# Attention of a two-layer decoder: masked per-head copies in the natural layout, float32 second scores in pairs of row groups

**Profiler page.** The page is one execution under the profiler, slowest core; times in us unless marked ns, Lnnn a source line. Parts: engine busy times, 40 slices in busy tenths (PEclk is TensorE's granted clock), DMA queues, the critical chain, the costliest instruction groups (busy, mean ns, idle before and its releaser), DMA issues. The chain is left out here.

```text
span 3534.7 us, 83306 instructions
## 1 busy us (share of the span) xinstructions
PE 2854.2 (81%) x29872; PEld 1912.7 (54%) x29874; DVE 1809.0 (51%) x5047; ACT 1775.1 (50%) x3101; POOL 922.8 (26%) x1133
## 2 busy tenths in 40 slices
PE   7999998999998843475566499999969999997343
PEld 4666665677776633343334256666636666665332
DVE  3466664555555772054445366666534444444622
ACT  2344443455553339543333167767726565664261
POOL 1011111111112420167777544444410000000004
PEclk6799998899996875588888699999959898997556
DMA  2000000000001100133333300000000000002113
GB/s 70 2 1 0 0 0 22 7 6 5 5 2 49 38 24 1 40 58 63 54 63 54 64 2 1 0 0 0 1 22 5 6 7 5 6 4 78 33 30 91
DMA packets 119353, 81.28 MB, mean 23 GB/s; under 512 B 31531, under 2 KB 107571, under 8 KB 118963
## 3 DMA queue, kind: packets, MB, share of 16 engines
q1 hardware_dynamic: 93811, 58.47, 5.7%
q0 software_dynamic: 25344, 20.01, 4.3%
HBM read 51.08 MB, written 31.57 MB: 23 GB/s over the span
## 5 line engine op out<-in xcount | busy, mean ns | idle before, releaser
L407 DVE TENSOR_REDUCE A_row_max<-A_ps_s 128x4 bf16<-128x512 f32 (+1 forms) x1024 | 597.9, 584 | 951.8 <-PE A_ps_s L547 883.1
L295 ACT ACTIVATE A_probs<-A_ps_st 128x512 f32<-128x512 f32 (+1 forms) x1024 | 610.0, 596 | 909.0 <-PE A_ps_st L509 903.6
L525 PE MATMUL A_ps_o<-A_probs,A_v_ones 128*32 128x128 f32 (+1 forms) x8192 | 456.7, 295 | 8.5 <-issue 7.4
L505 PEld LDWEIGHTS A_ps_st<-minus_identb,A_row_max 128*128 128x128 bf16 (+1 forms) x4096 | 360.0, 115 | 134.7 <-issue 71.2
L509 PE MATMUL A_ps_st<-A_q_parts,A_k_parts 32*128 32x128 f16 (+1 forms) x4096 | 429.7, 226 | 0.0
L505 PE MATMUL A_ps_st<-minus_identb,A_row_max 128*128 128x128 bf16 (+1 forms) x4096 | 416.4, 227 | 12.3 <-issue 12.3
L262 POOL TENSOR_TENSOR A_rstd<-A_var_eps,minus_half 128x1 f32<-128x1 f32 x256 | 149.0, 582 | 975.6 <-DVE A_var_eps L469 974.8
L547 PE MATMUL A_ps_s<-A_k_parts,A_q_parts 32*128 32x128 f16 (+1 forms) x4096 | 372.7, 212 | 3.5 <-DVE A_k_parts L451 1.6
L547 PEld LDWEIGHTS A_ps_s<-A_k_parts,A_q_parts 32*128 32x128 f16 x4096 | 213.5, 95 | 206.6 <-issue 173.3
L509 PEld LDWEIGHTS A_ps_st<-A_q_parts,A_k_parts 32*128 32x128 f16 (+1 forms) x4096 | 256.3, 105 | 103.6 <-issue 14.2
L1523 POOL DMA_INDIRECT acc<-M_experts_res,M_experts_to_now x144 | 234.7, 1630 | 133.9 <-issue 81.6
(11 more groups left out here) (237 smaller groups left out, 5267.7 us busy)
## 6 DMA issues: line engine op xcount, KB each, us to landing
table<-M_h SPq DMA_DIRECT2D x32, 256.0 KB, 2.4
A_cT<-in_ctxT SPq DMA_DIRECT2D x32, 154.0 KB, 2.2
acc<-x SPq DMA_DIRECT2D x4, 1024.0 KB, 4.5
M_experts_w_in<-in_M_wg SPq DMA_DIRECT2D x16, 256.0 KB, 2.7
M_experts_w_in<-in_M_wu SPq DMA_DIRECT2D x16, 256.0 KB, 3.0
M_experts_w_out<-in_M_wd SPq DMA_DIRECT2D x16, 256.0 KB, 3.8
acc<-x SPq DMA_DIRECT2D x1, 4096.0 KB, 14.1
M_experts_rows<-table,M_experts_from_now POOLq DMA_INDIRECT x144, 2.6
```

Source lines behind the costliest of these rows:

```text
L295: nc.scalar.activation(probs[0:nk, j, :], ps_st[0:nk, j % 2, :], ACT.Exp, scale=scale).then_inc(exp_done, 1)
L407: nc.vector.tensor_reduce(row_max[:, j, :], ps_s[:, j % 2, 0:4 * nk].rearrange("p (g k) -> p g k", g=4), AX.X, ALU.max).then_inc(max_done, 1)
L505: mm(bank[:, g * P:(g + 1) * P], row_max[:, j, g:g + 1].to_broadcast([P, nk]), c.minus_identb[:], start=first, stop=False, skip_group_chec ...
L525: ins = mm(ps_o[32 * g:32 * g + VW, j * P:(j + 1) * P], v_ones[0:nk, par, r, 4 * j + g, :], probs[0:nk, j, g * P:(g + 1) * P], start=True, ...
```

**Timings so far.**

- median of 3 executions: 3527.0 us (3479.24 to 3531.88)
- span of the profiled execution: 3534.7 us
- TensorE busy in the span: 2854.2 us (81%)
- VectorE, ScalarE, GpSimd busy: 1809.0, 1775.1, 922.8 us
- stages by the exponentials' windows: A0 to about 570 us, A1 to 1095, A2 2030 to 2590, A3 2590 to 3240
- A0, 200 to 250 us: TensorE busy 49.82 us, clock 1.00, 25 exponentials (units)
- A2, 2250 to 2300 us: TensorE busy 49.76 us, clock 1.00, 25 exponentials

**Reference program.**

```python
x = x + L0_attn(layernorm(x))                  # A0: biases, no mask
x = x + L0_xattn(layernorm(x), ctx, ctx)       # A1: 77 context rows per batch, biases
x = x + L0_ffn(layernorm(x))                   # M0: 16 experts that choose tokens
x = x + L1_attn(layernorm(x))                  # A2: rotary positions, causal mask
x = x + L1_xattn(layernorm(x), ctx, ctx)       # A3: relative bias per head
x = x + L1_ffn(layernorm(x))                   # M1: 8 experts, top 2, capacity 80

# each attention, per batch and head (HD = 8):
scores = q @ k.T * scale (+ bias, + causal mask)
out = softmax(scores) @ v                      # then all heads @ Wo (+ bo)
```

**Change tried.** The attention is rewritten; the mixtures of experts are as before. One cycle now handles one batch (four units), in a fixed order, and eight cycles make a loop body.

- The `spread` products are gone. GpSimd multiplies q and k (float32, natural layout) by 0/1 masks of one head out of four (`of_head`), giving `q_by_head` in float32 and `k_by_head` in float16, each with its four heads side by side; q is also cut to float16 (`q_hi`).
- The first scores of a unit are one product over 32 rows, `q_hi` x `k_by_head`, 4 x nk columns wide. The second scores are one float32 product over 32 rows, `k_all` x `q_by_head`, 512 columns wide; units are issued in pairs (0, 1) and (2, 3), whose rows lie in different groups of 32. The low halves of q and k are no longer made.
- First scores and projections share a ring of two banks (`ps_r`); second scores have four banks.
- Values of two units are added into one bank region with the heads of two units in one 32-row group, so that a batch has 256 columns of raw output and two transposes instead of 512 and four.
- The causal mask goes into the first scores by a product with minus identity on TensorE instead of a ScalarE copy. Half of A3's bias placing goes to VectorE. The normalization goes to GpSimd, except in A2. In A0 to A3, `wv` and `wo` are permuted to the new order of heads on the host.

In the diff below most removed lines are left out; they are the functions shown above.

```diff
@@ -26,17 +26,15 @@
 GB = 4
 NG = B // GB
 NU = 4 * B
-VW = 32
 NEG = -1e30
...
 CH = 16
-BODY = 32
-LN_AT = 0
-T_AT = 12
-Q_AT, K_AT, V_AT = 14, 16, 18
-QS_AT, KS_AT = 20, 24
-LAG_S = 28
+CYCLES = 8
+AGGR_AT, HT_AT, K_AT, Q_AT, V_AT = 1, 6, 7, 8, 9
+S01_AT, S23_AT, ST_AT, END_AT, BO_AT = 10, 11, 12, 13, 14
+SLOT = [4 * (2 * reg + i) + g for reg in range(2) for g in range(4) for i in range(2)]
...
-        q_parts = sb("q_parts", [P, 2, 4, GB * P], F16)
-        k_parts = sb("k_parts", [P, 2, 4, cols], F16)
...
+        q_all = sb("q_all", [P, GB * P], F32)
+        k_all = sb("k_all", [P, 2, cols], F32)
+        q_hi = sb("q_hi", [P, 2, GB * P], F16)
+        q_by_head = sb("q_by_head", [P, 2, GB, 4, P], F32)
+        k_by_head = sb("k_by_head", [P, 2, GB, 4, nk], F16)
...
-        ps_s = a.ps(f"{name}_ps_s", [P, 2, 512])
-        ps_st = a.ps(f"{name}_ps_st", [P, 2, 512])
-        ps_a = a.ps(f"{name}_ps_a", [P, 2, 512])
+        maskb = sb("maskb", [P, P], BF16) if causal else None
+
+        ps_r = a.ps(f"{name}_ps_r", [P, 2, 512])
+        ps_st = a.ps(f"{name}_ps_st", [P, 4, 512])
         ps_o = a.ps(f"{name}_ps_o", [P, 512])
...
+        def normalize(eng, i, k):
+            due, g, par = grp(i, k, HT_AT - 1)
+            if due and valid(g, NG):
+                eng.wait_ge(rstd_done, g + 1)
+                if not isinstance(g, int) or g >= 1:
+                    eng.wait_ge(hT_made, g)
+                if pool_norm:
+                    over = lambda t: t.rearrange("p (r d) -> p r d", d=1).to_broadcast([P, GB, D])
+                    nc.gpsimd.tensor_tensor(h[:], c.x[:, bass.ds(GB * g, GB), :], over(mean_var[:, GB * par:GB * par + GB, 0]),
+                                            ALU.subtract).then_inc(h_centred, 1)
+                    eng.wait_ge(h_centred, g + 1)
+                    nc.gpsimd.tensor_tensor(h[:], h[:], over(rstd[:, par, :]), ALU.mult).then_inc(h_done, GB)
...
+                def keep(i, k, j):
+                    n = 4 * seq(i, k, ST_AT) + j
+                    if causal and valid(n, NU):
+                        pool.wait_ge(exp_done, n + 1)
+                        pool.sem_inc(kept_from, 1)
+                        both = probs[:, j, :].rearrange("p (g t) -> p g t", g=4)
+                        nc.gpsimd.affine_select(both, both, [[0, 4], [1, P]], ALU.is_ge, 0.0, base=0,
+                                                channel_multiplier=-1).then_inc(kept_done, 1)
+                def cut_q(i, k):
+                    due, g, par = grp(i, k, Q_AT + 1)
+                    if due and valid(g, NG):
+                        pool.wait_ge(q_done, g + 1)
+                        pool.sem_inc(q_from, 1)
+                        nc.gpsimd.tensor_copy(q_hi[:, par, :], q_all[:]).then_inc(q_hi_done, 1)
+                def part_q(i, k, late, heads):
+                    due, g, par = grp(i, k, Q_AT + late)
+                    if due and valid(g, NG):
+                        for e in heads:
+                            nc.gpsimd.tensor_scalar(q_by_head[:, par, :, e, :], q_all[:].rearrange("p (r t) -> p r t", r=GB),
+                                                    c.of_head[:, e:e + 1], None, ALU.mult).then_inc(q_by_head_done, 1)
                 def body(i):
+                    for k in range(CYCLES):
+                        if biased and valid(b := seq(i, k, BO_AT), B):
+                            pool.wait_ge(x_done, b + 1)
+                            nc.gpsimd.tensor_tensor(blk(c.x, b), blk(c.x, b), w["bo"][:], ALU.add).then_inc(bo_done, 1)
+                        if pool_norm:
+                            normalize(pool, i, k)
                         if rope:
+                            due, g, par = grp(i, k, K_AT + 1)
+                            if due and valid(g, NG):
+                                pool.wait_ge(k_turned, 2 * g + 2)
+                                nc.gpsimd.tensor_tensor(k_all[:, par, :], k_all[:, par, :], rope_b[:, 0], ALU.add).then_inc(k_done, 1)
+                            due, g, par = grp(i, k, Q_AT + 1)
+                            if due and valid(g, NG):
+                                pool.wait_ge(q_turned, 2 * g + 2)
+                                nc.gpsimd.tensor_tensor(q_all[:], q_all[:], rope_b[:, 1], ALU.add).then_inc(q_done, 1)
+                        due, g, par = grp(i, k, K_AT + 1)
+                        if due and valid(g, NG):
+                            pool.wait_ge(k_done, g + 1)
+                            pool.sem_inc(k_from, 1)
+                            for e in range(4):
+                                if e:
+                                    keep(i, k, e - 1)
+                                nc.gpsimd.tensor_scalar(k_by_head[:, par, :, e, :],
+                                                        k_all[:, par, :].rearrange("p (r t) -> p r t", r=GB),
+                                                        c.of_head[:, e:e + 1], None, ALU.mult).then_inc(k_by_head_done, 1)
+                            keep(i, k, 3)
+                        else:
+                            keep(i, k, 0)
+                            cut_q(i, k)
+                            part_q(i, k, 2, (1,))
+                            keep(i, k, 1)
+                            part_q(i, k, 1, (0,))
+                            part_q(i, k, 2, (2,))
+                            part_q(i, k, 3, (3,))
+                            keep(i, k, 2)
+                            keep(i, k, 3)
+                        due, g, par = grp(i, k, GB)
+                        if due and valid(g, NG):
+                            pool.wait_ge(var_done, g + 1)
+                            nc.gpsimd.tensor_tensor(rstd[:, par, :], var_eps[:, par, :], c.minus_half[:],
+                                                    ALU.pow).then_inc(rstd_done, 1)
...
+                def exponent(i, k, j):
+                    n = 4 * seq(i, k, ST_AT) + j
+                    if valid(n, NU):
+                        act.wait_ge(st_made, n + 1)
+                        nc.scalar.activation(probs[0:nk, j, :], ps_st[0:nk, j, :], ACT.Exp, scale=scale).then_inc(exp_done, 1)
...
+                        exponent(i, k, 0)
+                        exponent(i, k, 1)
+                        exponent(i, k, 2)
+                        if valid(b := seq(i, k, END_AT), B):
+                            act.wait_ge(outT_made, b + 1)
+                            nc.scalar.activation(outT[:], ps_c[:, 256:384], ACT.Copy).then_inc(outT_done, 1)
+                        exponent(i, k, 3)
+                        if rel and valid(b := seq(i, k, S23_AT), B):
+                            place_bias(act, 4 * b + 2, 2, 1)
+                            place_bias(act, 4 * b + 3, 3, 1)
+                        if valid(b := seq(i, k, ST_AT), B):
+                            act.wait_ge(pv_made, b + 1)
+                            nc.scalar.activation(outT_raw[:], ps_o[:, 0:2 * P], ACT.Copy).then_inc(raw_done, 1)
...
+                def row_maxima(n, j, bank):
+                    if valid(n, NU):
+                        dve.wait_ge(s_made, n + 1)
+                        nc.vector.tensor_reduce(row_max[:, j, :], ps_r[:, bank, 0:4 * nk].rearrange("p (g k) -> p g k", g=4),
+                                                AX.X, ALU.max).then_inc(max_done, 1)
...
+                        b = seq(i, k, S23_AT)
+                        row_maxima(4 * b + 2, 4 * ((k - S23_AT) % 2) + 2, turn_bank(k, 2))
+                        e = seq(i, k, END_AT)
+                        if valid(e, B):
+                            dve.wait_ge(tok_made, e + 1)
+                            tok = ps_c[:, 0:2 * P].rearrange("p (s z) -> p s z", s=8)
+                            nc.vector.reciprocal(recip[:].rearrange("p (s i) -> p s i", i=2), tok[:, :, HD:2 * HD + 2:HD + 1]
+                                                 ).then_inc(recip_done, 1)
+                        if valid(s := seq(i, k, 0), B):
+                            nc.vector.bn_stats(stats[:, k, :], blk(c.x, s)).then_inc(stats_done, 1)
+                        if valid(e, B):
+                            dve.wait_ge(recip_done, e + 1)
+                            tok = ps_c[:, 0:2 * P].rearrange("p (s z) -> p s z", s=8)[:, :, 0:2 * HD + 2].rearrange(
+                                "p s (i v) -> p s i v", i=2)[:, :, :, 0:HD]
+                            by = recip[:].rearrange("p (s i v) -> p s i v", i=2, v=1).to_broadcast([P, 8, 2, HD])
+                            nc.vector.tensor_tensor(out_tok[:].rearrange("p (s i v) -> p s i v", i=2, v=HD), tok, by,
                                                     ALU.mult).then_inc(tok_done, 1)
+                        row_maxima(4 * b + 3, 4 * ((k - S23_AT) % 2) + 3, turn_bank(k, 3))
+                        if rel and valid(b, B):
+                            place_bias(dve, 4 * b, 0, 0)
+                            place_bias(dve, 4 * b + 1, 1, 0)
+                        f = seq(i, k, S01_AT)
```

(179 more changed lines are left out.)

553 lines of the change are left out of this document (156 added, 397 removed).

**Forecast.** TensorE was taken to bound the four attention stages. The terms -64 (first two stages), +20 (causal stage) and -80 (last stage) sum to about -125 us, giving 3400 us, between 3210 and 3650.

**Effect.** Slower: a run takes 11.2% more time than it did.

The changed kernel takes 3933.5 us (median of 4 executions, 3902 to 4050) against 3529.4 us before (4 executions, 3479 to 3551). The ratio is 1.112, with a 95% interval of 1.097 to 1.126: it is slower by 11%, and lies outside the forecast range. The ratio counts only those executions that are within 1.5% of the fastest of their kernel. The profiled execution has a span of 3900.5 us, 366 us more than the one before.

A forecast was written before the change was run, and what follows sets the result against it.

The forecast's parts named there:

- 80 us off for A3: Last attention stage: clock at 0.86, half of bias placing moves from ScalarE to VectorE; steadier feeding gives back about 80 us.
- The overlap of the pairs: Second scores: paired float32 products on different array rows partly overlap, so the pairs come to 1.7 to 2.6 us a batch.
- The rival that it named as strongest: Second scores: paired products don't overlap, 3.4 us instead of about 2.1 in 256 batches, some +330 us, near 3690; no separate chance.
- The gain in the first two stages: First two attention stages: -1.6 + 0.8 + 0.1 to 0.3 of new waits, about -0.5 us a batch, 64 us for 128 batches.
- The causal stage, A2: Causal stage: mask product on TensorE, 4 x 0.22 us, and masked copies between GpSimd's selects make values wait: +20 us.
- the 0.86 that the forecast names: Last attention stage before the change: it waits and drops to 0.86 of the clock.
- The forecast's 2285 us for the four stages: All four attention stages before the change: said to fill about 2285 of 3535 us.

**Why the prediction was wrong.**

The forecast was 3400 us; the measured time is 3933 us against 3529 us before.

**Main cause, and the step that failed: in A3, the last attention stage, two copies stand too late in VectorE's list, and the wait that they make also keeps TensorE at half clock.** The forecast took 80 us off for A3: half of its bias placing moves to VectorE, and TensorE is fed more steadily. It named A3's lower clock as what could be regained, but gave no sum for the 80 us, and the term had the wrong sign. The stage grew from 620 to 960 us, 340 of the 366 us between the two profiled executions. The two copies of a batch stood behind a row maximum, a reciprocal, statistics, a division and another row maximum, so TensorE waited 2.28 us for them in each batch, and its clock was 0.51 over the stage. With these copies alone moved ahead of the first of those maxima the stage took 470 us, at clock 1.00 and 7.2 us a batch instead of 15.2, and the kernel 3464 us instead of 3933 (the fastest executions 3399 and 3902). Of the 8.0 us a batch that the move gave back, 2.3 us were the wait; the other 5.7 us were busy time at the lower clock (678.76 us for 211 exponentials is 12.87 us a batch, against 7.21). On the same chip the kernel before took 3514 us, so the forecast 3400 us was not quite reached even then. A like wait put into A1, the cross-attention of the first layer, took that stage from 6.67 to 13.9 us a batch at clock 0.51, in one execution. The traces also show the moment: in A3 the clock had come up to 1.00 at 2789 us, TensorE waited from 2792.5 to 2794.8 us, and from 2796 us on the clock was at half again.

The Trainium skill, "TensorE: Matmul & The Clock Gate", section "A second HAM failure mode: psum-queue depth-cycling", says of a matmul kernel that cycles through PSUM banks that TensorE idles briefly between groups, so frequently that its clock swings between half and full speed and the kernel loses throughput by it. The traces agree for brief waits that recur, though here other engines make them: in the causal stage A2 the clock stood at 1.00 up to 2222 us, at 0.50 from 2224 to 2228 us and at 1.00 again from 2230 us. In A3 they show more than a swing: the clock was at 0.50 in most windows of 50 us and at 0.57 in the others.

**The overlap of the pairs: right.** The forecast put a pair of float32 products on different groups of 32 rows at 0.85 to 1.3 us; it took 1.06 and 0.96 us, as long as one product that fills all rows (1.06). The rival that it named as strongest, products that do not overlap, did not occur. The gain in the first two stages, A0 and A1, was forecast as 0.5 us a batch, 64 us in all; it is 0.81 and 0.74 (7.95 to 7.14, 7.41 to 6.67), 99 us in all. Together the two are 140 us shorter, but most of the other 41 us are no merit of the forecast: the profile before has TensorE at half clock for 100 us at the start of A0, which cost about 42 us, and the profile after has not. The Trainium skill, "TensorEngine Tiling (Array Packing)", section "Key Properties", says that separate tiles can load weights and multiply in parallel; the pair's 1.06 us for two products agrees.

**The causal stage, A2: right in kind, wrong in size.** It was forecast 20 us slower, since values would wait for GpSimd's selects, and became 120 us longer. The masked copies had no duration in the profile before. They take 1.56 us each, more than the 1.27 us of the adds, and one stands between every two selects once in four batches. TensorE then waited 45.2 us in 500 for the selects, and its clock fell to 0.90. With the copies of k on VectorE (478 ns each) these waits were 9.0 us, the clock 1.00 and the stage 80 us shorter, 40 us longer than before the change; what makes these 40 us was not tried.

**What the sum left out.** All of its terms were work at full clock plus waits added once. The profile before already had a stage with small waits and a lower clock, A3: 19.7 us of waits in 500, and clock 0.90 (the 0.86 that the forecast names is one window of 50 us). That hinted that a new wait could cost more than its length. The sum read that row as a loss to be recovered and did not ask which new wait the change could bring there. Nor did it allow for a clock that differs between executions. With A3's copies early, A1, whose code was the same, stood at half clock for nearly 380 us of the profiled execution, against 85 us in the changed kernel, and took 580 us instead of 450; what decides this stays open. The forecast's 2285 us for the four stages are 2220 us from first to last exponential (560 + 490 + 550 + 620), which changes none of its terms.

**What to carry to other kernels.**

When work moves to an engine that is mostly idle, look at where in that engine's list it lands and what stands ahead of it, not at its share of busy time: VectorE was busy 27% of A3 (213.97 of 800 us) and still made TensorE wait in each batch. A wait of TensorE that comes back in every cycle costs its own length and may cost the clock as well, so the first thing to remove is the one that recurs, even if it is short. Ahead of a rewrite, list for each wait of TensorE the engine that ends it and all that this engine must do first.

**What was not expected of the hardware.**

- With a wait of 2.3 to 2.4 us once in 14 to 15 us, TensorE was at half clock for whole stages (0.50 to 0.51 over 800 us) each time that such a wait was there: in A3 of three profiles, and in A1 of the one with the wait added. In the two profiles with A3's copies early, A3 was at 1.00 from 30 us after its first exponential on.
- Being busy did not bring the clock back at once. In A1 of the kernel with A3's copies early, TensorE was busy for 300.00 of 300 us at clock 0.50, without a wait, at 11.8 us a batch (102 exponentials in 300 us). The identical code ran at 1.00 and 6.67 us a batch in the changed kernel, from 600 us on. The kernel before has it too: 100.00 of 100 us busy at 0.50 in A0. What ends such a spell is not shown.
- GpSimd takes 1.56 us to multiply 128x512 float32 elements by a value per row, where its causal select of the same size takes 0.64 us.
